# Wide attention on eight cores: two heads on the two halves of the rows, softmax sums inverted as a whole on the vector engine, no copies of operands

## The chip, the cores and the metric

The program runs on all eight cores of one Trainium2 chip. Each core works on one sequence of the batch (512 positions of 128 features) and does not talk to the others. The metric is the time of one execution in device microseconds, taken on the slowest core. All rows are of core 3, the slowest core of the profiled execution.

The engines have short names: PE is TensorE (matmuls), PEld its weight loads, DVE is VectorE, ACT is ScalarE, POOL is GpSimd, SP is SyncE, which here only issues transfers.

## The reference

Eight blocks follow one another, each adding to the residual `x`: attention in patches, a product-key feed-forward layer, **wide attention**, the product-key layer again, attention, a linear layer, attention, a linear layer. The change touches the wide attention alone:

```python
def _L0_attn_b_ref(x, kernel, WO):          # x is the layernorm of the residual
    B, S, D_IN = (2, 256, 128)
    H, D_HEAD = (16, 64)
    b, s, _ = x.shape                        # s = 512 here
    q = jnp.einsum('bsm,hmd->bhsd', x, kernel[0])
    k = jnp.einsum('bsm,hmd->bhsd', x, kernel[1])
    v = jnp.einsum('bsm,hmd->bhsd', x, kernel[2])
    scale = jnp.float32(1.0 / (d * d * h))
    scores = jnp.einsum('bhsd,bhtd->bhst', q, k) * scale
    attn = jax.nn.softmax(scores, axis=-1)
    out = jnp.einsum('bhst,bhtd->bhsd', attn, v)
    out = jnp.transpose(out, (0, 2, 3, 1)).reshape(b, s, d * h)
    return jnp.einsum('bsf,fm->bsm', out, WO[0])
```

So there are 16 heads of 64 features, and for each head a 512 x 512 matrix of scores, its softmax over the keys and its product with the values.

## The kernel before

Each block is a stage: a Python function that records one program for each engine. Engines run their programs in order, and wait for one another by semaphores alone. `wide_attention` holds the stage in question; nothing else is touched. There is no scheduler: the order of the work is the order of the calls in the step loops, written out by hand, and differs from engine to engine.

The 16 heads are taken as 8 **pairs** (`PAIRS`). The stage starts with the layernorm (`Norms`; L764 on POOL, L769 on DVE), transposes the result and projects the pairs 0 and 1. Then comes a loop of 10 **steps** of four quarters (`u` = 0 to 3). In step s the exponentials of pair s are made, the row maxima of pair s+1, the projections of pair s+2, and the values of pair s-1 are weighed and its sums inverted.

- Precision: queries and keys are split into a first part (rounded, type fp32r) and a second part, the rest. `first_part` (ACT, L1524) writes the one, `second_part` (DVE, L1607) the other, one head at a time, on 64 rows. `q_ab` holds both parts of a head's queries one under the other on 128 rows, `k_aa` the first part of its keys twice; the second copies are made by `copy_first_part` (ACT, L1530).
- `scores_for_max` (PE, L1715): one 128-row product for each head and each 128 queries, 8 for a pair, in two banks in turn; `maximum` (DVE, L1612) reduces each. `turn_maxima` (PE, L1728) transposes the 8 maxima, `max_row` (DVE, L1620) takes them out, and SP sends them by a transfer (L1504) to row 64 of `q_am`.
- `scores_for_exp` (PE, L1743 and L1744): two products for each head and 128 keys; the second has 65 rows, of which the last is the maximum times the -1 in `k_b1`. ACT takes the exponential (L1545).
- POOL adds the four blocks of exponentials of a head (L1492 to L1496).
- `weigh_values` (PE, L1758): v times the exponentials, in fp32, both heads on the two halves of the output rows.
- Softmax sums: `add_sums` (PE, L1774), copy by ACT (L1550), `turn_sums` (PE, L1783) so that the 1024 sums lie on 128 rows and 8 columns, `invert_sums` (DVE, L1624) on 128x8, `spread_reciprocals` (PE, L1791) back to 128x512, and `normalise` (DVE, L1630) with a copy of the weighed values made by ACT (L1556).
- `project_out` (PE, L1801) adds all pairs in one bank; DVE adds the result to `x` (L1675).

A matmul in fp32 shows as two instructions in the profile, one in fp32r as one.

## Time and profile before

| | |
|---|---|
| times of the runs | 493.56 and 520.08 us (median 506.82) |
| profiled execution, its own time | 494.08 us |
| its span on core 3, first to last instruction | 492.3 us |
| around the span | 1.8 us |
| spans of the eight cores | 485.3 to 492.3 us |
| wide attention on core 3 | 117 to 263.2 us of the span |
| busy over the whole span | PE 86%, DVE 62%, ACT 54%, POOL 27% |

The shares are averages over eight stages with different limits. The wide attention is 30% of the span, and what the change is worth is read there. The two times lie 5% apart; the profiled execution agrees with the lower one.

### The profile page before, as it was taken

To read this page: it belongs to the slowest core of one execution; us is meant where nothing else is said; L and a number is where in the kernel's file an instruction comes from. 1 tells how busy PE (TensorE), PEld (TensorE's weight loads), DVE (VectorE), ACT (ScalarE), POOL (GpSimd) and SP (SyncE) were. 2 spreads that over 40 slices of the span, in tenths; PEclk is the share of its full clock that TensorE was granted. 3 is DMA by queue.
4 is the path that set the end of the run, shared out by engine and by line. 5 is a ranking of instruction groups with operands and counts; after the bars stand their busy time and mean duration, and the time that the engine had idled before them with its cause. 6 is when DMAs were issued, how large, how long until landed. Compare 5 with 4: busy or idle time off the path is not lost.

```text
span 492.3 us, 6321 instructions; the slowest of 8 cores (485.3 to 492.3 us)
## 1 busy us (share of the span) xinstructions
PE 425.5 (86%) x2210; PEld 240.5 (49%) x2210; DVE 304.1 (62%) x716; ACT 264.8 (54%) x490; POOL 131.0 (27%) x104
## 2 busy tenths in 40 slices
PE   6798785896778999999997768999999968999984
PEld 3465532694444555556554237954433354443332
DVE  3551369975585765666123999448899034899803
ACT  2353258541667677764431757144877514487740
POOL 3700165303016465466422762010000011000001
PEclk9855597889799999999998868995699979579999
DMA  4410250000000000000003000000000000000000
GB/s 101 103 19 3 54 119 0 1 1 2 0 0 2 1 0 2 2 0 2 0 1 70 6 2 0 1 0 0 3 1 3 1 0 0 3 1 2 1 1 21
DMA packets 14430, 6.50 MB, mean 13 GB/s; under 512 B 9056, under 2 KB 13792, under 8 KB 14400
## 3 DMA queue, kind: packets, MB, share of 16 engines
q1 hardware_dynamic: 13728, 4.66, 4.2%
q0 software_dynamic: 672, 1.45, 1.4%
q8 instruction: 18, 0.29, 0.2%
q14 instruction: 12, 0.10, 0.1%
HBM read 5.71 MB, written 0.26 MB: 12 GB/s over the span
## 4 chain that ended last, share of the span: by engine, by line
PE 67%; DVE 22%; ACT 5%; issue 2%; POOL 2%; DMA 1%; DVEq 0%; ACTq 0%; POOLq 0%
PE banks L597 9%; PE banks L1758 6%; PE banks L664 6%; DVE ffn_gate L1080 4%; PE banks L545 3%; PE banks L1743 3%; PE banks L1715 3%; PE banks L1744 3%; DVE ffn_cand L1057 3%; PE banks L1169 3%; PE banks L1703 3%; PE banks L1175 2%; DVE attn_rowmax L464 2%; PE banks L673 2%; DVE ffn_top L1055 2%
## 5 line engine op out<-in xcount | busy, mean ns | idle before, releaser
L464 DVE TENSOR_REDUCE attn_rowmax<-banks 128x1 f32<-128x512 f32 x128 | 81.2, 680 | 12.6 <-PE banks L597 12.2
L409 ACT ACTIVATE attn_probs<-banks 128x512 f32<-128x512 f32 x128 | 67.9, 603 | 22.2 <-PE banks L604 21.9
L764 POOL TENSOR_TENSOR norm_rstd<-norm_var_eps,power 128x4 f32<-128x4 f32 x8 | 9.1, 1140 | 229.2 <-DVE norm_var_eps L757 229.2
L1612 DVE TENSOR_REDUCE wide_rowmax<-banks 128x1 f32<-128x512 f32 x64 | 43.9, 691 | 32.1 <-PE banks L1715 31.7
L597 PE MATMUL banks<-attn_k_rows,attn_q_rows 64*128 64x512 f32 x128 | 61.1, 557 | 1.0 <-DVE attn_rowmax L464 0.6
L604 PE MATMUL banks<-attn_q_rows,attn_k_rows 64*128 64x512 f32 x128 | 57.5, 521 | 0.9 <-ACT attn_probs L409 0.9
L1545 ACT ACTIVATE wide_probs<-banks 128x512 f32<-128x512 f32 x64 | 36.8, 596 | 31.4 <-PE banks L1744 29.2
L597 PEld LDWEIGHTS banks<-attn_k_rows,attn_q_rows 64*128 64x128 f32 x128 | 25.4, 225 | 33.6 <-issue 21.7
L1492 POOL TENSOR_TENSOR wide_part_sums<-wide_probs 128x512 f32<-128x512 f32 x15 | 19.1, 1271 | 66.4 <-ACT wide_probs L1545 66.4
L1758 PE MATMUL banks<-wide_probs,wide_v 128*64 128x512 f32 x128 | 34.2, 616 | 0.0
L664 PE MATMUL banks<-attn_probs,spread_v_one 128*32 128x512 f32 x256 | 32.9, 602 | 0.0
L960 POOL TENSOR_TENSOR ffn_pair<-ffn_sim 128x2048 f32<-128x2048 f32 x8 | 30.1, 3774 | 4.6 <-ACT ffn_sim L991 4.6
L1169 PEld LDWEIGHTS banks<-ffn_diag,ffn_gate 128*128 128x128 f32 x256 | 29.7, 193 | 3.4 <-issue 1.9
L1169 PE MATMUL banks<-ffn_diag,ffn_gate 128*128 128x128 f32 x256 | 30.1, 276 | 1.1 <-DVE ffn_gate L1088 1.1
L1715 PE MATMUL banks<-wide_k_aa,wide_q_ab 128*128 128x512 f32 x64 | 27.0, 430 | 4.1 <-ACT wide_k_aa L1530 1.5
L1080 DVE SCALAR_TENSOR_TENSOR ffn_gate<-ffn_pair,ffn_best,ffn_gate 128x512 f32<-128x512 f32 x32 | 29.3, 971 | 0.0
L604 PEld LDWEIGHTS banks<-attn_q_rows,attn_k_rows 64*128 64x128 f32 x128 | 24.1, 208 | 8.4 <-issue 5.0
L1743 PE MATMUL banks<-wide_q_ab,wide_k_aa 128*128 128x512 f32 x64 | 26.4, 412 | 0.5 <-ACT wide_probs L1545 0.5
L1157 PE MATMUL banks<-ffn_xnT,ffn_w_wg 128*128 128x512 f32 x16 | 12.4, 867 | 15.0 <-DVE ffn_mlp_silu L1108 15.0
L1744 PE MATMUL banks<-wide_q_am,wide_k_b 65*128 65x512 f32 x64 | 25.4, 396 | 0.0
L732 PE MATMUL banks<-ident 128*128 128x512 f32 x30 | 18.8, 752 | 4.0 <-POOL ident L1882 1.5
L1016 ACT ACTIVATE ffn_gate<-ffn_pair,ffn_neg_best 128x512 f32<-128x512 f32 x32 | 20.4, 709 | 0.0
(251 smaller groups left out, 800.0 us busy)
## 6 DMA issues: line engine op xcount, KB each, us to landing
wide_w_q_whole<-in_L_attn_b_kernel_dram SPq DMA_DIRECT2D x1, 512.0 KB, 4.6
wide_w_k_whole<-in_L_attn_b_kernel_dram SPq DMA_DIRECT2D x1, 512.0 KB, 6.9
wide_w_wv<-in_L_attn_b_kernel_dram SPq DMA_DIRECT2D x1, 512.0 KB, 7.9
wide_w_wo<-in_L_attn_b_WO_dram SPq DMA_DIRECT2D x2, 256.0 KB, 6.8
lin_w_w<-in_L_ffn_W_dram SPq DMA_DIRECT2D x2, 256.0 KB, 4.3
attn_q_rows<-attn_maxT SPq DMA_DIRECT2D x32, 2.0 KB
x<-in_L_attn_a_x_dram SPq DMA_DIRECT2D x1, 256.0 KB, 2.9
ffn_w_wq<-in_L_ffn_Wq_dram SPq DMA_DIRECT2D x1, 256.0 KB, 4.3
```

Of the source, the lines that this page charges most:

```text
L409: act.activation(probs[:, slot, first:first + SEQ], ps_exp[(UNITS * step + unit) % 3], ACT.Exp, scale=D ** -0.5).then_inc(exp_done, 1)
L464: dve.tensor_reduce(rowmax[:, step % 2, u:u + 1], bank, AX.X, ALU.max).then_inc(max_done, 1)
L597: return pe.matmul(bank, q[:, tile(unit)], k, start=True, stop=True)
L604: return pe.matmul(bank, k[:, tile(unit)], q, start=True, stop=True)
L664: last = pe.matmul(pv_banks[group][32 * j:32 * (j + 1), :], lhs, probs[:, slot, SEQ * kt:SEQ * (kt + 1)], start=(kt == 0), stop=(kt == TIL ...
L1080: dve.scalar_tensor_tensor(gate[:, b, h, :], pair[:, n, h].rearrange("p a k -> p (a k)"), best[:, n, h, TOP - 1:TOP], gate[:, b, h, :], AL ...
L1169: last = pe.matmul(ps_gate[b][:, P * c:P * (c + 1)], gate[:, b, h, P * c:P * (c + 1)], diag[:, b, h, :], start=(h == 0), stop=(h == PK_HEA ...
L1612: dve.tensor_reduce(rowmax[:, pair % 2, unit:unit + 1], ps_max[unit % 2], AX.X, ALU.max)\
L1715: pe.matmul(ps_max[unit % 2], q_ab[:, pair % SLOTS, h, tile(t)], k_aa[:, pair % SLOTS, h, :], start=True, stop=True).then_inc(max_full, 1)
L1743: pe.matmul(bank, k_aa[:, pair % SLOTS, h, keys], q_ab[:, pair % SLOTS, h, :], start=True, stop=False)
L1744: pe.matmul(bank, k_b1[:, pair % SLOTS, h, keys], q_am[:, pair % SLOTS, h, :], start=False, stop=True)\
L1758: last = pe.matmul(ps_pv[D * j:D * (j + 1), :], v[:, kt, D * head:D * (head + 1)], probs[:, pair % 2, j, SEQ * kt:SEQ * (kt + 1)], start=( ...
```

## The change

The stage is written anew with the same pairs and the same three-pair pipeline.

- **Rows.** `part_a` and `part_b` hold the first and second parts of both heads of a pair, one head on rows 0 to 63, the other on rows 64 to 127. `first_part` and `second_part` are one instruction of 128 rows for a pair instead of two of 64. The copies (`copy_first_part`) are gone.
- **Scores for the maxima** are the product of the first parts alone, 64 rows for each head, the two heads right after each other on the two halves of the rows, into two neighbouring banks. One DVE reduction of 1024 columns (`maxima`) takes both. There is no second pair of banks: the next products wait for it.
- **Scores for the exponentials** are four products of 64 rows for each head: a with a, a with b, b with a, and the row of maxima with -1 (`max_rows` and `minus`, each 128 rows with zeros except on rows 0 and 64). Head alternates with head.
- **Sums** stay where `add_sums` put them, repeated over 64 rows; `invert_sums` inverts 128x512 of them on DVE in two halves, in quarters 1 and 2, before `max_row`. `turn_sums`, `spread_reciprocals`, `copy_sums` and `copy_out` are gone. `turn_maxima` now waits for both halves, as it writes the same bank.
- **POOL** adds exponentials block by block; its memsets wait for the layernorm (`xn_done`) instead of `rstd_done`.
- **The last pair** is weighed one quarter behind its exponentials, in a bank of its own; its sums are finished by PE (`add_last_sums`), and inverted, normalised and projected in four tiles. There are 8 steps instead of 10.

The core of the diff:

```diff
+        minus = s.sb("minus", [P, P], F32R)
+        max_rows = s.sb("max_rows", [P, 2, SEQ], F32R)
-        q_ab = s.sb("q_ab", [P, SLOTS, 2, SEQ], F32R)
-        q_am = s.sb("q_am", [D + 1, SLOTS, 2, SEQ], F32R)
-        k_aa = s.sb("k_aa", [P, SLOTS, 2, SEQ], F32R)
-        k_b1 = s.sb("k_b1", [D + 1, SLOTS, 2, SEQ], F32R)
+        part_a = {n: s.sb(f"{n}_a", [P, SLOTS, SEQ], F32R) for n in "qk"}
+        part_b = {n: s.sb(f"{n}_b", [P, SLOTS, SEQ], F32R) for n in "qk"}
...
+        ps_max = program.banks[:, 0:2 * SEQ]
+        ps_heads_max = [s.ps() for h in range(2)]
+        ps_exp = [s.ps() for h in range(2)]
...
+        def max_unit_at(step, u):
+            pair, t = (step + 2, 0) if u == 3 else (step + 1, u + 1)
+            return (pair, t) if pair < PAIRS else None
...
-            pool.wait_ge(norms.rstd_done, 1)
-            pool.memset(k_b1[D:D + 1, :, :, :].bitcast(F32), -1.0).then_inc(minus_set, 1)
+            pool.wait_ge(xn_done, TILES)
+            pool.memset(max_rows[:].bitcast(F32), 0.0).then_inc(minus_set, 1)
+            pool.memset(minus[:].bitcast(F32), 0.0).then_inc(minus_set, 1)
...
+            def maxima(pair, t):
+                dve.wait_ge(max_full, TILES * pair + t + 1)
+                dve.tensor_reduce(rowmax[:, pair % 2, :, t], ps_max.rearrange("p (h k) -> p h k", h=2),
+                                  AX.X, ALU.max).then_inc(max_done, 1)
...
+            def invert_sums(pair, tiles):
+                bank = ps_last_sums if pair == LAST else ps_misc
+                columns = slice(P * tiles.start, P * tiles.stop)
+                dve.wait_ge(sums_full, pair + 1)
+                if pair:
+                    dve.wait_ge(normed_done, TILES * pair)
+                dve.reciprocal(rsum[:, columns], bank[:, columns]).then_inc(rsum_done, tiles.stop - tiles.start)
...
+            def scores_for_max(pair, t):
...
+                if pair or t:
+                    pe.wait_ge(max_done, TILES * pair + t)
+                for h in range(2):
+                    last = pe.matmul(ps_heads_max[h], part_a["q"][rows(h), pair % SLOTS, tile(t)],
+                                     part_a["k"][rows(h), pair % SLOTS, :], start=True, stop=True)
+                last.then_inc(max_full, 1)
...
             def turn_maxima(pair):
-                pe.wait_ge(max_done, UNITS * (pair + 1))
+                pe.wait_ge(max_done, TILES * (pair + 1))
...
-                    pe.wait_ge(sumT_done, pair - 1)
+                    pe.wait_ge(rsum_done, TILES * (pair - 1))
...
+                for n, (k, q) in enumerate((("a", "a"), ("a", "b"), ("b", "a"), ("max", "max"))):
+                    for h in range(2):
...
+                        last = pe.matmul(ps_exp[h], left, right, start=(n == 0), stop=(n == 3))
```

The order of one full step on DVE before, from its first reduction on: the units of the next pair's maxima (`wide_rowmax`), `wide_normed` of the pair two back, the second parts of queries and keys, the row of maxima (`wide_maxT`) and the inverted sums (`wide_rsum`).

```order
L1612 TENSOR_REDUCE wide_rowmax<-banks 128x1 x3
L1630 TENSOR_TENSOR wide_normed<-banks,wide_outT 128x512
L1612 TENSOR_REDUCE wide_rowmax<-banks 128x1 x5
L1607 TENSOR_TENSOR wide_q_ab<-banks,wide_q_ab 64x512
L1620 CAST wide_maxT<-banks 8x128
L1607 TENSOR_TENSOR wide_q_ab<-banks,wide_q_ab 64x512
L1624 RECIPROCAL wide_rsum<-banks 128x8
L1607 TENSOR_TENSOR wide_k_b<-banks,wide_k_aa 64x512 x2
```

The same step on DVE in the change, from the second part of the queries in quarter 0 to the last piece of quarter 3:

```order
L1567 TENSOR_TENSOR wide_q_b<-banks,wide_q_a 128x512
L1572 TENSOR_REDUCE wide_rowmax<-banks 128x2
L1567 TENSOR_TENSOR wide_k_b<-banks,wide_k_a 128x512
L1588 RECIPROCAL wide_rsum<-banks 128x256
L1572 TENSOR_REDUCE wide_rowmax<-banks 128x2
L1588 RECIPROCAL wide_rsum<-banks 128x256
L1580 CAST wide_maxT<-banks 8x128
L1572 TENSOR_REDUCE wide_rowmax<-banks 128x2
L1594 TENSOR_TENSOR wide_normed<-banks,wide_rsum 128x512
```

The two inversions now stand behind the second part of the keys and ahead of the row of maxima; before, one small inversion stood behind that row.

PE before, from the weighed values of quarter 2 to the end of a step (L1728 is `turn_maxima`, L1691 the value projection that only the steps 0 to 3 have):

```order
L1758 MATMUL banks<-wide_probs,wide_v 64x512 x2
L1728 MATMUL banks<-ident,wide_rowmax 8x128
L1743 MATMUL banks<-wide_q_ab,wide_k_aa 128x512
L1744 MATMUL banks<-wide_q_am,wide_k_b 128x512
L1743 MATMUL banks<-wide_q_ab,wide_k_aa 128x512
L1744 MATMUL banks<-wide_q_am,wide_k_b 128x512
L1783 MATMUL banks<-ident,wide_sumT 128x128 x4
L1691 MATMUL banks<-wide_w_wv,wide_xnT 128x512
L1758 MATMUL banks<-wide_probs,wide_v 64x512 x2
L1791 MATMUL banks<-ident,wide_rsum 64x128 x8
```

The same place on PE in the change (L1727 are the weighed values, L1692 is `turn_maxima`, L1679 the products for the maxima, L1710 those for the exponentials):

```order
L1727 MATMUL banks<-wide_probs,wide_v 64x512 x2
L1692 MATMUL banks<-ident,wide_rowmax 8x128
L1679 MATMUL banks<-wide_k_a,wide_q_a 128x512 x2
L1710 MATMUL banks<-wide_q_a,wide_k_a 128x512 x2
L1710 MATMUL banks<-wide_q_b,wide_k_a 128x512 x2
L1710 MATMUL banks<-wide_q_a,wide_k_b 128x512 x2
L1710 MATMUL banks<-wide_max_rows,wide_minus 128x512 x2
L1656 MATMUL banks<-wide_w_wv,wide_xnT 128x512
L1727 MATMUL banks<-wide_probs,wide_v 64x512 x2
```

Every product of the last quarter stands behind `turn_maxima`, in both kernels; gone are the transposes of the sums and the spread reciprocals. The first instruction of the next step's exponentials follows after one more pair of L1679.

## Rows read from the trace of the kernel before

**Rows 1.** The page, part 4: the chain that ended last, share of the span by engine.

```profile
PE 67%; DVE 22%; ACT 5%; issue 2%; POOL 2%; DMA 1%; DVEq 0%; ACTq 0%; POOLq 0%
```

**Rows 2.** Windows from step to step: length, then busy us and instructions by engine, clock.

```profile
117.00:140.97 23.97, 14.44 (x38) 7.26 (x36) 17.53 (x29) 12.56 (x22) 4.80 (x3) 0.86 0.00 1
140.97:151.82 10.85, 8.69 (x34) 5.81 (x34) 8.57 (x13) 9.65 (x19) 4.52 (x4) 1.00 0.00 0
...
210.50:224.57 14.07, 14.07 (x74) 7.93 (x72) 9.23 (x15) 10.27 (x19) 7.75 (x7) 1.00 0.00 0
224.57:240.64 16.07, 16.07 (x97) 10.22 (x97) 7.30 (x12) 6.00 (x11) 8.47 (x7) 1.00 0.01 1
240.64:263.20 22.56, 20.94 (x131) 11.62 (x129) 4.51 (x10) 6.74 (x12) 5.31 (x5) 1.00 0.00 1
```

**Rows 3.** The chain that ended last, in order of time, within step 5: start, us, what.

```profile
215.93 1.01 PE banks L1758 x4
216.94 0.86 PE banks L1774 x4
217.80 0.88 PE banks L1703 x3
218.68 0.23 PE banks L1715
...
221.08 0.20 PE banks L1728
...
222.24 0.44 PE banks L1783 x4
...
223.69 0.87 PE banks L1791 x16
```

**Rows 4.** Groups by line: shapes, count, busy us, mean ns of one, idle before.

```profile
L1612 DVE TENSOR_REDUCE wide_rowmax<-banks 128x1 f32<-128x512 f32 x64 | 43.9, 691 | 32.1 <-PE banks L1715 31.7
...
L1607 DVE TENSOR_TENSOR wide_q_ab<-banks,wide_q_ab 64x512 fp32r<-64x512 f32 x16 | 11.0, 689 | 2.8 <-ACT wide_q_ab L1524 2.4
...
L1524 ACT ACTIVATE wide_q_ab<-banks 64x512 fp32r<-64x512 f32 x16 | 9.4, 587 | 1.3 <-PE banks L1703 1.1
...
L1620 DVE CAST wide_maxT<-banks 8x128 fp32r<-8x128 f32 x8 | 2.2, 279 | 2.8 <-PE banks L1728 2.8
...
L477 DVE RECIPROCAL attn_rsum<-banks 128x16 f32<-128x16 f32 x8 | 2.0, 246 | 23.2 <-PE banks L673 23.2
...
L1624 DVE RECIPROCAL wide_rsum<-banks 128x8 f32<-128x8 f32 x8 | 1.7, 208 | 18.9 <-PE banks L1783 18.9
```

**Rows 5.** Timeline of PE in a later attention stage, 64-row products on both halves.

```profile
356.86 0.49 PE L597 MATMUL banks<-attn_k_rows,attn_q_rows 64*128 64x512 f32 x1
...
357.20 0.39 PE L597 MATMUL banks<-attn_k_rows,attn_q_rows 64*128 64x512 f32 x1
357.20 0.39 PE L604 MATMUL banks<-attn_q_rows,attn_k_rows 64*128 64x512 f32 x1
```

**Rows 6.** Line L769 by tile: ns min/median/max of one, first and last start.

```profile
L769 DVE TENSOR_SCALAR lin_xn<-x,norm_mean_var,norm_rstd x8: 339/342/346, 400.9 to 486.1; 128x128 f32<-128x128 f32 x8
...
L769 DVE TENSOR_SCALAR wide_xn<-x,norm_mean_var,norm_rstd x4: 327/1448/2757, 119.6 to 122.5; 128x128 f32<-128x128 f32 x4
```

**Rows 7.** Timeline of POOL at the start of the wide attention.

```profile
119.58 2.65 POOL L1512 MEMSET wide_k_b<- 1x3072 f32 x1
```

**Rows 8.** Timeline of PE in the first feed-forward stage: start, us, idle before.

```profile
84.28 2.08 PE L1157 MATMUL banks<-ffn_xnT,ffn_w_wg 128*128 128x512 f32 x2 [3.93 <-DVE ffn_mlp_silu L1108]
```

**Rows 9.** Windows of 2 us there; the number after POOL is the granted clock.

```profile
82.00:84.00 2.00, 0.00 (x0) 0.00 (x0) 1.93 (x7) 1.97 (x3) 0.00 (x0) 0.63 0.00 0
84.00:86.00 2.00, 1.72 (x2) 0.84 (x3) 1.97 (x11) 0.69 (x2) 1.69 (x2) 0.50 0.00 0
```

**Rows 10.** The chain in the patch stage: a transfer of maxima, start and us.

```profile
20.84 3.63 DMA patch_q_rows<-patch_maxT
```

**Rows 11.** Transfers by line: engine, count, size, median us from issue to landing.

```profile
out_dram<-x SPq DMA_DIRECT2D x1, 256.0 KB, 2.3
```

More of the change, by code:

```diff
@@ L1527, in copy_first_part @@
[L1527 to L1531 removed]
+                act.activation(part_a[n][:, pair % SLOTS, :], bank_of(n, pair), ACT.Copy).then_inc(a_done[n], 1)
             def copy_v(n):
@@ L1672, in _ @@
-            dve.wait_ge(y_full, 1)
-            for half in range(2):
-                tiles = slice(2 * half, 2 * (half + 1))
-                dve.tensor_tensor(x[:, tiles, :], x[:, tiles, :],
-                                  ps_q[:].rearrange("p (t d) -> p t d", t=TILES)[:, tiles, :], ALU.add)\
-                    .then_inc(x_ready, 2)
+            second_part("q", 0)
+            for t in range(TILES):
+                maxima(0, t)
+                if t == 0:
+                    second_part("k", 0)
@@ new lines, in _ @@
+            max_row(0)
+            second_part("q", 1)
+            second_part("k", 1)
+            maxima(1, 0)
+            for step in range(PAIRS):
+                for u in range(TILES):
+                    if max_unit_at(step, u) is not None:
+                        maxima(*max_unit_at(step, u))
+                    if u < 2 and step + 2 < PAIRS:
+                        second_part("qk"[u], step + 2)
+                    if u in (1, 2) and step:
+                        invert_sums(step - 1, slice(2 * (u - 1), 2 * u))
+                    if u == 2 and step + 1 < PAIRS:
+                        max_row(step + 1)
+                    if u == 3 and step:
+                        normalise(step - 1, slice(0, TILES))
@@ L1679, in _ @@
+            for t in range(TILES):
+                invert_sums(LAST, slice(t, t + 1))
+                normalise(LAST, slice(t, t + 1))
+                if t == 2:
+                    add_out(0)
+            add_out(1)
         @s.tensor
@@ L1730, in scores_for_exp @@
[L1730 to L1745 removed]
+                    pe.wait_ge(v_done, 3)
+                else:
+                    pe.wait_ge(rsum_done, TILES * (pair - 1))
@@ L1761, in weigh_values @@
+                for h in range(2):
+                    head = 2 * pair + h
+                    last = pe.matmul(pv_bank(pair)[rows(h), :], v[:, kt, D * head:D * (head + 1)],
+                                     probs[:, pair % 2, h, kt, :], start=(kt == 0), stop=(kt == TILES - 1))
                 if kt == TILES - 1:
@@ L1766, in add_sums @@
                 pe.wait_ge(ones_set, 1)
+                pe.wait_ge(part_done, 2 * (pair + 1))
+                pe.wait_ge(maxT_done, min(pair + 2, PAIRS))
                 for h in range(2):
-                    pe.wait_ge(part_done[h], pair + 1)
-                if pair:
-                    pe.wait_ge(normed_done, pair)
-                else:
-                    pe.wait_ge(maxT_done, 2)
-                for h in range(2):
-                    last = pe.matmul(ps_misc[D * h:D * (h + 1), :], ones[:], part_sums[:, pair % 2, h, :],
+                    last = pe.matmul(ps_misc[rows(h), :], ones[:], part_sums[:, pair % 2, h, :],
@@ new lines, in project_out @@
+            def project_out(pair, tiles):
+                if pair == 0:
+                    pe.wait_ge(b_done["q"], PAIRS)
+                    pe.wait_ge(b_done["k"], PAIRS)
+                    pe.wait_ge(v_done, 2 * FIRST_V)
+                for t in tiles:
+                    pe.wait_ge(normed_done, TILES * pair + (t + 1 if pair == LAST else TILES))
+                    last = pe.matmul(ps_y[t // 2][:, tile(t % 2)], normed[:, pair, tile(t)], wo[:, pair, :],
+                                     start=(pair == 0 and t % 2 == 0),
+                                     stop=(pair == LAST and t % 2 == 1))
+                    if pair == LAST:
+                        last.then_inc(y_full, 1)
@@ L1817, in _ @@
             values(0)
-            for unit in range(UNITS):
-                scores_for_max(0, unit)
-                if unit == 1:
-                    values(1)
-                if unit in (3, 5):
-                    projection("qk"[unit // 5], 1)
+            scores_for_max(0, 0)
+            values(1)
+            scores_for_max(0, 1)
+            projection("q", 1)
+            scores_for_max(0, 2)
+            projection("k", 1)
+            scores_for_max(0, 3)
             turn_maxima(0)
```

394 lines of the change are left out of this document (150 added, 244 removed).

## The prediction

> **What bounds the kernel now.** I read the page's chain first: two thirds of it is PE [rows 1]. Then I cut the span where the wide attention's steps begin [rows 2]. The stage lasts from 117 to 263.2 us. In steps 5 and 6, and the same holds from step 1 on, PE is busy without a gap and the clock is full, while in step 5 DVE works 9.2, ACT 10.3 and POOL 7.8 of 14.07 us. So a step costs what PE has to do. In the chain of step 5 the pieces are [rows 3]: weighed values 1.01 us in each of four quarters, sums 0.86, two projections of 0.88, one 512-column fp32r product every 0.23 us (24 of them, 8 for maxima and 16 for exponentials), turned maxima 0.20, turned sums 0.44, spread reciprocals 0.87. That makes 4.04 + 0.86 + 1.76 + 5.5 + 0.20 + 0.44 + 0.87 = 13.7 of 14.07.
>
> **What the change takes from PE.** In the later attention, two 64-row products on the two halves of the rows start at the same moment, 357.20, the pair 0.34 us after the pair before [rows 5]. I take it that this holds here: the 8 products for the maxima become 4 slots of 0.23 us, and the 32 half-row products for the exponentials 16 slots, as many as before. Gone are 0.92 + 0.44 + 0.87 = 2.2 us; the switch from fp32 to row halves costs 0.1 each quarter. PE's own work is 12.0 us a step. The copies leave ACT, which was not the bound; POOL's additions stay the same in number.
>
> **What it puts on DVE, and where.** A step has 4 reductions of 1024 columns. A cast of 128 columns takes 0.279 us, an operation of 512 columns 0.689 [rows 4]: 1.07 ns a column and 0.142 us fixed, so 1.22 us each. Then two second parts and one normalisation of 0.69, a row of maxima of 0.28, and two inversions of 256 columns. The inversion decides. Its rows are 8 columns in 0.208 us and 16 in 0.246 [rows 4]. By their difference a column costs 4.75 ns; with the 0.142 us fixed, the row of 16 gives 6.5 ns and the row of 8 gives 8.25. With 8.25 the 16 columns would take 0.274, so I stay below: 5.5 ns, half an inversion H = 0.165 + 1.41 = 1.57 us, with ends 1.39 (4.75 ns) and 1.81 (6.5 ns). DVE's work is then 4.9 + 2.1 + 0.3 + 3.1 = 10.4 us, below PE's 12.0. But it stands in one chain.
>
> The Trainium skill ("VectorE: DVE Perf Modes", section "First, the fixed hardware budget") says that the reciprocal is an iterative division with a repeat count of 8, and gives the engine 0.96 GHz. If that is 8 cycles a column, the estimate is 8.3 ns and H = 2.27 us; the rows of 8 and 16 columns lie between this rule and one cycle a column.
>
> **The chain of one step**, from its first product (steps 1 to 5). Quarter 0 on PE: 0.34 + 4 x 0.23 = 1.27, values 1.01, projection 0.88: 3.2 us. Quarter 1: 1.27 + 1.01 + sums 0.86 + projection of the keys 0.88 = 4.0, so 7.2. In DVE's order the first inversion stands behind the second part of these keys, though the sums are ready 0.9 us earlier: ACT's first part 0.6 and DVE's second part 0.7 pass first. Then H, a reduction 1.2, H. `turn_maxima` waits for both halves: it is free at 7.2 + 0.6 + 0.7 + 1.2 + 2H + 0.4 for four hand-overs between engines (an estimate from gaps of up to 0.1 us) = 10.1 + 2H = 13.2 us. PE comes there at 7.2 + 1.27 + 1.01 = 9.5 and **waits 3.7 us**, with all of quarter 3 queued behind it, and ACT and POOL behind that. Then 0.2 for the turn, 2.3 for quarter 3 and 0.1: the step lasts 12.7 + 2H = 15.85 us, where step 5 took 14.07 [rows 2]: +1.8. (Steps 1 to 3 carry a value projection more, in both kernels.) Five steps: **+9.0 us** (72.75 us before, by their starts 151.82 and 224.57).
>
> **The transfer of the maxima** starts 0.3 us after the turn and is needed 2.6 us after it; before, four more products, the turned sums and the spread reciprocals lay between. It fits if it lands within 2.3 us. A transfer of maxima on the chain took 3.63 us, beside weight loads [rows 10]; a store of 256 KB lands in 2.3 [rows 11]. I take 2.3, as nothing else is moving, and price nothing; at 3.63 it costs 1.3 us a step, unless the clock is low there, since the products that cover it then take longer.
>
> **The clock.** PE has had no such pause in this stage. In the feed-forward stage it waited 3.93 us, and the granted clock went from full to half (2.4 to 1.2 GHz): 0.63 in the window in which it fell, 0.50 in the next, and a pair of instructions took 2.08 us [rows 8, 9]. A wait of 3.7 us in each of five steps should do the same. The low stretch then lies on quarter 3 and the next quarter 0, which are on the chain. Between 84.28 and 86 us at least 1.7 us of work ran low, and the prologue of the wide attention, with mean clock 0.86 over 24 us, was low for 6.7 us [rows 2, 9]. I take 2.6 us of low work for each wait, of which half is lost: 1.3 us, times five **+6.5 us** (0 if it never falls, 8.5 at 1.7 each).
>
> **The start and the two ends.** The layernorm's four pieces run from 119.6 to 122.9 us, one of them for 2.76 us, beside POOL's memset of 2.65 us; in another stage a piece takes 0.34 [rows 6, 7]. The memsets now wait for the layernorm: -2.0 us. In the rest of the prologue, four reductions of 1.22 us that cannot overlap their products (0.4 us each) replace eight of 0.69, and the copies go: -0.2, give or take 2. Step 0 has no inversion: turn at 7.65, then 2.5: 10.2 for 10.85, **-0.65**. Step 6 has output projections in place of the others, of 1 us each (8 instructions of 128 columns; four of that size take 0.44 [rows 3]); its sums are ready at 6.6, then 2H + 1.25 to 11.0, then 0.2 + 1.0 + 3.1 with two projections and no maxima: 15.4 for 16.07, **-0.65**. Step 7 with the end: PE works 15.8 us without a stop, its last sums are ready at 16.85; four tiles of an inverted quarter (0.87), a normalisation (0.29) and 0.08 between, and the additions to `x`, take 6.1: 22.95 for 22.56, **+0.4**.
>
> **The sum.** -2.2 - 0.65 + 9.0 + 6.5 - 0.65 + 0.4 = +12.4 us on the profiled execution's own 494.08 us (span 492.3): **506.5 us**, 2.5% slower. The median of the two runs shown is 506.82 because one of them took 5% longer; 493.56 and 494.08 are the level I compare with, so a time near that median is a slowdown here. A measurement of this kernel can tell about 2% from no change.
>
> **Rivals.**
> - *The clock holds.* The wait is there but not long or regular enough for a fall. For it: PE is otherwise fully busy, and 2.2 us of idle time in step 0 (8.69 busy of 10.85) left the clock at 1.00 [rows 2]. Against: the 3.93 us. It gives 494.1 + 5.9 = 500.0, and up to 503 if the transfer is then late.
> - *The inversion is dearer*, 8.25 ns a column by the row of 8 [rows 4]: H = 2.25, and 14 times H lies on the path (ten halves in steps 1 to 5, two in step 6, four quarters at the end): 14 x 0.68 = +9.5, 516.0. The skill's repeat count of 8 would come to the same place.
> - *The inversion is as cheap as any pass of DVE.* The rows of few columns may be start-up alone. At 1.07 ns, H = 0.41: the steps are 13.5 us, PE waits 1.4 and the clock holds. 494.1 + 5.9 - 14 x 1.16 = 483.8, and +1.3 where PE's own work sets steps 6 and 7: 485.1, 1.8% faster. Without a fall of the clock the change breaks even at H = 1.15, 3.9 ns a column. Against it: 0.208 to 0.246 for 8 columns more.
> - *The halves don't run side by side* as here they feed long accumulations. Each quarter grows by 1.2 us, three of four on the chain, and in steps 0, 6 and 7 nearly all: 529. Against: the rows of the later attention.
>
> **Chances.** Forecast 0.47 (its own range 502 to 512), clock holds 0.24, dearer inversion 0.08, cheap inversion 0.13, no halves 0.03, something unnamed 0.05. The range takes in the forecast, the held clock with H at 1.39 (14 x 0.18 = 2.5 below 500) and most of the dearer inversion: 496 to 517. It leaves out the cheap inversion and 529. Slower by over 2% begins at 504: most of the forecast, the dearer inversion and 529: 0.55. Within 2%: most of the held clock, the low end of the forecast and most of the cheap inversion: 0.36. Faster by over 2% (under 484): 0.09.
>
> **What would show it.** In the profile after, RECIPROCAL of 128x256 at 1.4 to 1.8 us; the turned maxima waiting on it 3 to 4 us in each of steps 1 to 5; the granted clock at 0.5 for some us after each wait; half-row products starting in pairs every 0.23 us; the layernorm of this stage in 1.4 us or less; steps of 16 to 17.5 us. I am wrong if the inversion is under 0.8 us, if PE reaches the turn after DVE has finished, or if another wait (the single pair of maxima banks, the transfer) comes ahead of the inversions.

## The result and the profile after

The changed kernel takes 524.0 us (median of 11 runs, 522.3 to 537.6) against 517.2 for the kernel before (10 runs, 492.8 to 523.5). On the runs that can be compared the ratio is 1.060, with an interval of 1.057 to 1.062. Forecast were 506.5 us and a range up to 517: the direction was right, the size was more than twice what I gave, 29 us for 12.4.

The ratio compares the low level of before, 492.8 to 494.8 us, whose profiled execution has no core below a mean granted clock of 0.87, with runs of the change in which some cores had stretches at a clock of 0.81. In the profiled execution the cores 2, 3, 6 and 7 spend 239 to 241 us behind the wide attention, in stages that the change does not touch, where the cores 0, 1 and 5 spend 227 to 230. The profile after, cores 0 to 3 and their mean granted clock:

```profile
core 0: 506.7 us, clock 0.862
core 1: 509.7 us, clock 0.847
core 2: 521.9 us, clock 0.803
core 3: 521.2 us, clock 0.806
```

On core 2 a window in a later attention stage reads 0.81 where core 0 reads 1.00 (the number after POOL's count); first core 0, then core 2:

```profile
380.00:400.00 20.00, 19.18 (x119) 6.70 (x119) 16.71 (x35) 14.97 (x30) 0.00 (x0) 1.00 0.01 2
```

```profile
380.00:400.00 20.00, 19.64 (x113) 6.90 (x111) 17.34 (x34) 13.71 (x27) 0.00 (x0) 0.81 0.01 2
```

So I split the 29 us. A later run of the changed kernel in which every core had a mean clock of 0.84 or more took **514.2 us**; such runs of the kernel before took 493.1 to 494.8. Against 493.6 that is 1.042: **some 20.6 us belong to the change**, the rest to which cores were slowed. By cores the same: the median span of cores at 0.84 or more is 510.4 us in the first runs (29 cores) and 510.1 in the later ones (21), against 489.7 (48 cores) for before.

**Where the 20 us are.** Core 0 of both kernels, cut at the turned maxima of each pair (L1692, before L1728). The rows are step 2, later steps to step 6, each from turn to turn, and step 7 with the end; the clock is the number after POOL's count. First before, then after:

```profile
160.25:175.12 14.87, 14.87 (x76) 8.15 (x75) 9.24 (x16) 10.69 (x20) 7.68 (x6) 1.00 0.01 2
...
204.86:218.86 14.00, 14.00 (x73) 7.87 (x72) 9.24 (x16) 10.19 (x19) 7.68 (x6) 1.00 0.01 1
218.86:233.28 14.42, 14.42 (x83) 8.53 (x82) 8.59 (x15) 7.78 (x14) 7.67 (x6) 1.00 0.01 1
233.28:261.10 27.82, 26.16 (x175) 15.72 (x173) 5.71 (x13) 8.41 (x15) 7.64 (x6) 1.00 0.00 1
```

```profile
160.30:178.90 18.60, 15.06 (x70) 6.17 (x69) 10.34 (x10) 6.14 (x11) 7.47 (x6) 0.91 0.00 0
...
197.40:216.80 19.40, 15.86 (x70) 6.78 (x69) 10.34 (x10) 6.14 (x11) 7.48 (x6) 0.85 0.00 1
216.80:235.60 18.80, 15.27 (x67) 6.89 (x68) 10.31 (x10) 5.54 (x10) 7.49 (x6) 0.83 0.00 1
235.60:251.30 15.70, 14.42 (x78) 7.09 (x79) 9.12 (x8) 4.34 (x8) 6.62 (x6) 0.89 0.01 2
251.30:279.30 28.00, 24.99 (x141) 12.76 (x140) 10.56 (x16) 5.43 (x10) 5.87 (x5) 0.97 0.00 1
```

PE was busy without a gap at full clock [rows 2]. Now it stands idle 3.5 us in each of the steps 1 to 5, and the clock's mean in the steps 2 to 6 is 0.83 to 0.91. The chain shows why; core 0, step 4 from the projection of the keys on, and the start of the quarter behind the turn:

```profile
209.98 0.91 PE banks L1668 x3
...
210.91 0.61 ACT wide_k_a L1524
...
212.15 1.75 DVE wide_rsum L1588
213.90 1.08 DVE wide_rowmax L1572
214.98 1.67 DVE wide_rsum L1588
216.65 0.14 issue
216.78 0.37 PE banks L1692
217.16 0.72 PE banks L1679 x2
217.88 1.71 PE banks L1710 x7
219.59 1.90 PE banks L1727 x4
```

From the keys' projection to the turned maxima there is only ACT's first part, the start of DVE's second part, the two half inversions and the reduction between them, as forecast. Behind the turn everything runs at half speed: 1.90 us for weighed values that take 1.01. By windows of 2 us, the clock after POOL's count:

```profile
214.00:216.00 2.00, 0.00 (x0) 0.00 (x0) 2.00 (x2) 0.00 (x0) 1.43 (x2) 1.00 0.00 0
216.00:218.00 2.00, 1.22 (x5) 0.90 (x7) 0.99 (x3) 0.00 (x0) 0.00 (x0) 0.61 0.00 0
218.00:220.00 2.00, 2.00 (x10) 0.96 (x10) 1.15 (x1) 0.38 (x1) 0.00 (x0) 0.50 0.01 2
220.00:222.00 2.00, 2.00 (x6) 0.50 (x4) 0.41 (x1) 0.71 (x2) 1.71 (x2) 0.50 0.00 0
222.00:224.00 2.00, 2.00 (x12) 1.18 (x10) 1.49 (x2) 0.29 (x1) 0.79 (x1) 0.69 0.03 8
```

The groups that answer to [rows 4] and [rows 6], on core 0: reductions of 1024 columns, inversions of 256 and of 128, and the turn with what ended its idle time (19.0 us in six waits: 3.54 in each of the steps 1 to 5 and 1.27 in step 6):

```profile
L1572 DVE TENSOR_REDUCE wide_rowmax<-banks 128x2 f32<-128x1024 f32 x32 | 38.8, 1212 | 15.5 <-PE banks L1679 15.5
L1588 DVE RECIPROCAL wide_rsum<-banks 128x256 f32<-128x256 f32 x14 | 24.3, 1743 | 9.1 <-PE banks L1738 9.1
...
L1588 DVE RECIPROCAL wide_rsum<-banks 128x128 f32<-128x128 f32 x4 | 3.8, 951 | 2.7 <-PE banks L1751 2.7
L1692 PE MATMUL banks<-ident,wide_rowmax 128*8 128x128 f32 x8 | 2.6, 320 | 21.2 <-DVE wide_rsum L1588 19.0 <-DVE wide_rowmax L1572 2.3
```

```profile
L769 DVE TENSOR_SCALAR wide_xn<-x,norm_mean_var,norm_rstd x4: 344/347/352, 116.9 to 117.6; 128x128 f32<-128x128 f32 x4
```

### The profile page after: what moved, and what is told of

Same layout as the page of the kernel before. It is cut to its first block, busy times and chain, and to the rows that moved or that the text cites. A ratio compares the mean times of both kernels' runs of the same rounds, so it can differ in the third digit from the quotient of the medians.

```text
span 521.9 us, 6180 instructions; the slowest of 8 cores (506.7 to 521.9 us)
## 1 busy us (share of the span) xinstructions
PE 441.9 (85%) x2186; PEld 235.2 (45%) x2186; DVE 309.6 (59%) x678; ACT 228.0 (44%) x426; POOL 127.4 (24%) x106
## 4 chain that ended last, share of the span: by engine, by line
PE 65%; DVE 24%; ACT 5%; issue 2%; DMA 1%; POOL 1%; DVEq 0%; POOLq 0%
PE banks L597 9%; PE banks L664 7%; PE banks L1727 6%; PE banks L1710 5%; DVE wide_rsum L1588 5%; DVE ffn_gate L1080 3%; PE banks L545 3%; PE banks L1169 3%; PE banks L732 3%; DVE ffn_cand L1057 3%; DVE wide_rowmax L1572 3%; PE banks L1668 2%; PE banks L1679 2%; PE banks L1656 2%; PE banks L673 2%
## 5 line engine op out<-in xcount | busy, mean ns | idle before, releaser
L604 PE MATMUL banks<-attn_q_rows,attn_k_rows 64*128 64x512 f32 x128 | 60.1, 554 | 0.8 <-ACT attn_probs L409 0.8
L1572 DVE TENSOR_REDUCE wide_rowmax<-banks 128x2 f32<-128x1024 f32 x32 | 38.8, 1211 | 16.0 <-PE banks L1679 16.0
L1513 POOL TENSOR_TENSOR wide_part_sums<-wide_part_sums,wide_probs 128x512 f32<-128x512 f32 x28 | 35.0, 1270 | 35.7 <-ACT wide_probs L1537 35.6
L1727 PE MATMUL banks<-wide_probs,wide_v 128*64 128x512 f32 x128 | 37.8, 680 | 0.0
L664 PE MATMUL banks<-attn_probs,spread_v_one 128*32 128x512 f32 x256 | 36.6, 665 | 0.0
L1588 DVE RECIPROCAL wide_rsum<-banks 128x256 f32<-128x256 f32 (+1 forms) x18 | 28.1, 1566 | 11.8 <-PE banks L1738 9.1
L1169 PEld LDWEIGHTS banks<-ffn_diag,ffn_gate 128*128 128x128 f32 x256 | 32.7, 210 | 2.8 <-issue 1.9
L1169 PE MATMUL banks<-ffn_diag,ffn_gate 128*128 128x128 f32 x256 | 32.9, 293 | 0.7 <-DVE ffn_gate L1088 0.7
L1510 POOL TENSOR_TENSOR wide_part_sums<-wide_probs 128x512 f32<-128x512 f32 x16 | 20.1, 1275 | 54.5 <-ACT wide_probs L1537 54.5
L732 PE MATMUL banks<-ident 128*128 128x512 f32 x30 | 21.6, 853 | 3.7 <-POOL ident L1841 1.5
L1692 PE MATMUL banks<-ident,wide_rowmax 128*8 128x128 f32 x8 | 2.5, 308 | 21.3 <-DVE wide_rsum L1588 19.0
L1016 ACT ACTIVATE ffn_gate<-ffn_pair,ffn_neg_best 128x512 f32<-128x512 f32 x32 | 20.4, 707 | 0.0
```

What stands on the lines that cost most here:

```text
L604: return pe.matmul(bank, k[:, tile(unit)], q, start=True, stop=True)
L664: last = pe.matmul(pv_banks[group][32 * j:32 * (j + 1), :], lhs, probs[:, slot, SEQ * kt:SEQ * (kt + 1)], start=(kt == 0), stop=(kt == TIL ...
L732: pe.matmul(bank, ident[:], ident[:].unsqueeze(1).to_broadcast([P, TILES, P]), start=True, stop=True)
L1169: last = pe.matmul(ps_gate[b][:, P * c:P * (c + 1)], gate[:, b, h, P * c:P * (c + 1)], diag[:, b, h, :], start=(h == 0), stop=(h == PK_HEA ...
L1513: last = pool.tensor_tensor(part, part, p[:, kt, :], ALU.add)
L1572: dve.tensor_reduce(rowmax[:, pair % 2, :, t], ps_max.rearrange("p (h k) -> p h k", h=2), AX.X, ALU.max).then_inc(max_done, 1)
```

## The experiments

Twelve kernels were run, on three chips, four on each. Since the clock of 0.81 strikes cores of any kernel, each has two measures: the median of whole runs, and the median span of the cores with a mean clock of 0.84 or more. Their number is in brackets; on the first chip (518.6 before) nearly no core had that clock, and medians of two or four cores are weak.

| kernel | runs, median us | before, same chip | cores at 0.84 or more | before, same chip |
|---|---|---|---|---|
| changed, again | 524.6 | 522.7 | 510.1 (21) | 489.7 (48) |
| 8 columns inverted | 508.8 | 518.6 | 479.0 (4) | 487.3 (2) |
| four fillers | 529.9 | 518.6 | 498.2 (4) | 487.3 (2) |
| three fillers | 519.2 | 518.4 | 499.2 (28) | 489.3 (70) |
| inverted twice | 549.8 | 518.4 | 535.5 (25, see below) | 489.3 (70) |
| head by head | 524.5 | 522.7 | 510.4 (22) | 489.7 (48) |
| before, memset moved | 510.1 | 522.7 | 489.0 (36) | 489.7 (48) |
| sums turned on the way | 528.2 | 518.6 | none | 487.3 (2) |
| sums as before | 516.4 | 522.7 | 493.0 (40) | 489.7 (48) |
| maxima turned first | 512.1 | 518.6 | 488.7 (2) | 487.3 (2) |
| the same, again | 503.4 | 518.4 | 485.8 (36) | 489.3 (70) |
| the same, with a filler | 511.4 | 518.4 | 483.8 (40) | 489.3 (70) |

**The inversion's cost taken away.** `dve.reciprocal` gets 8 columns of each half, the last pair's four quarters included. The kernel leaves out the rest of the inversion: those columns hold 1.0, set once by POOL, so its output is not the reference's.

```diff
-                dve.reciprocal(rsum[:, columns], bank[:, columns]).then_inc(...)
+                few = slice(columns.start, columns.start + 8)
+                dve.reciprocal(rsum[:, few], bank[:, few]).then_inc(...)
```

> The changed kernel with each inversion cut to its first 8 columns (the rest of the inverted sums is preset to 1.0 once), so nearly all of the inversion's time leaves DVE and every wait, order and product stays. Left out: most of the inversion. Theory A, the inversions on the chain to the turned maxima are the cost and the clock falls are their consequence: the wait of the turned maxima falls from 3.5 us to 1 us or less, the granted clock stays at 1.00 through the stage, a step lasts 13 to 13.5 us instead of 18.5, the stage ends near 250 us and the whole takes 478 to 486 us, ratio 0.96 to 0.98. Theory B, half-row products, the one pair of maxima banks or the later transfer are the cost: the time stays above 500 us. Theory C, only half of the slowdown comes from this stage and the granted clock of 0.81 between 290 and 467 us on four cores has nothing to do with the inversions: the stage ends near 250 us, but those cores still show 0.81 and the slowest core takes 12 to 15 us more than the others.

Measured: ratio 0.985 (0.981 to 0.988), where the changed kernel is above 1. The inversion takes 0.200 us, and no wait for an inversion is left at the turn, only 2.3 us for reductions. In the profiled execution all eight cores had the clock of 0.81, for which the 508.8 us stand and the ratio is a little above what was expected. On the four cores of a high clock the median span is 479 us, some 31 below the changed kernel (510.1 on another chip) and 8 below the kernel before: the inversion costs more than the change loses, and the rest of the change gains some of it back. Theory A holds; B had over 500 us, but its waits are not there, and the kernel before has 518.6 on this chip. A half stands for C: the 0.81 is there without any inversion on the chain.

```profile
L1590 DVE RECIPROCAL wide_rsum<-banks 128x8 f32<-128x8 f32 x18 | 3.5, 200 | 11.8 <-PE banks L1740 9.1 <-PE banks L1753 2.7
L1694 PE MATMUL banks<-ident,wide_rowmax 128*8 128x128 f32 x8 | 2.3, 290 | 2.7 <-DVE wide_rowmax L1573 2.3
```

**The cost doubled.** Each inversion of pairs 0 to 6 runs twice.

```diff
+                if pair < LAST:
+                    last.then_inc(twice, 1)
+                    dve.wait_ge(twice, 2 * pair + tiles.stop // 2)
+                    last = dve.reciprocal(rsum[:, columns], bank[:, columns])
```

> The changed kernel with every inversion of pairs 0 to 6 done twice, one after the other. Measured so far: an inversion of 256 columns takes 1.74 us, two of them stand on the chain to the turned maxima in each of steps 1 to 6. Theory: 6 times 3.4 us, +20.5 us and the wait of the turned maxima grows from 3.5 to 7 us; the loss by the clock stays as it is, or grows by at most 0.5 us a step, as the low stretch begins with the end of the wait. Cores at a clock of 0.80 or more: 530 to 534 us, where the changed kernel has 510. If part of the inversion lay under other work, less than 14 us.

Measured: 545.2 to 551.1 us. Its falls are longer, so even a core without the 0.81 has a mean clock near 0.83; the 25 cores between 0.80 and 0.84 have a median of 535.5 us, +25.4 where 20 to 24 was expected. Step 1, whose wait comes before the first of the falls behind an inversion, grew from 16.0 to 19.8 us (core 3 below), by more than the 3.4 us of two more inversions: they lie on the chain whole. The steps 2 to 6 grew by 3.9 us on average; their clock is 0.79 to 0.83, so the fall costs a little more after a longer pause.

```profile
145.60:165.40 19.80, 12.51 (x66) 5.80 (x66) 13.16 (x11) 6.32 (x12) 9.82 (x8) 0.95 0.00 1
165.40:188.20 22.80, 15.57 (x69) 6.61 (x70) 13.85 (x12) 6.14 (x11) 7.49 (x6) 0.80 0.00 0
188.20:211.60 23.40, 16.12 (x70) 6.84 (x70) 13.85 (x12) 6.14 (x11) 7.48 (x6) 0.79 0.00 1
```

**The pause filled.** Products of no use, ahead of the turned maxima; waits and inversions stay.

```diff
+                    if u == 2 and 1 <= step < PAIRS - 2:
+                        pe.wait_ge(b_done["k"], step + 3)
+                        keep_clock_up(pe, ps_proj["k"], ident, 4)
```

> The changed kernel with four filler products in steps 1 to 5, issued ahead of the turned maxima into the free projection bank of the keys, so that TensorE works through the wait; the inversions and their chain are untouched. If the pause itself makes the granted clock fall: the clock stays at 1.00 from 160 to 245 us, quarter 3 takes 2.3 us instead of 4 or more, a step lasts 16 to 17 us instead of 18.8, and the stage ends 8 to 12 us earlier, at 266 to 272 us. If the clock falls for another reason, the step stays at 18.5 us or grows. For the 0.81 clock after 290 us: if it follows from the falls in this stage it is gone too and the whole takes 495 to 500 us; if it does not, it is 508 to 514 us.

> The changed kernel with three filler products ahead of the turned maxima in steps 1 to 5, where the earlier run had four, which took 4.42 us at a clock of 0.81 and so outlasted the wait of 3.5 us. Four cost nothing at full clock and took the cores at a clock of 0.84 or more from 510.4 to 499.7 us. Three take 2.7 us at full clock and 3.3 at 0.81: if they hold the clock, cores at 0.84 or more end at 498 to 501 us and the slow ones at 519 to 523 instead of 526; if the last 0.8 us without work are enough for a fall, 503 to 511.

With four: ratio 1.022 (1.018 to 1.025), on a chip where 28 of 32 cores had a mean clock below 0.84; the other four have a median of 498.2 us (the 499.7 of the expectation above is one of the four). At a clock of 0.81 the four fillers take 4.42 us and push the turn back. With three, on another chip: 499.2 us on 28 cores, the profiled execution 503.96 us with every core at 0.865 or more, against 514.2 for the changed kernel in such a run. From step 1 on the clock holds to the last turn; the fall at the start of the stage, of which more below, is still there. The inversions still end the wait. Core 3, from turn to turn, steps 2 and 4 to 6:

```profile
161.70:178.60 16.90, 16.17 (x75) 6.86 (x75) 10.34 (x10) 6.14 (x11) 7.51 (x6) 1.00 0.00 0
...
195.60:212.60 17.00, 16.24 (x75) 6.97 (x75) 10.34 (x10) 6.14 (x11) 7.51 (x6) 1.00 0.01 2
212.60:228.60 16.00, 15.23 (x73) 6.70 (x73) 10.24 (x10) 5.54 (x10) 7.51 (x6) 1.00 0.00 0
228.60:242.80 14.20, 12.89 (x78) 6.70 (x79) 9.05 (x8) 4.34 (x8) 6.59 (x6) 1.00 0.01 2
```

So it is the pause that lets the clock fall. This run parts the 20.6 us: **11 us are the clock** of the steps 1 to 6 (510.1 to 499.2), **10 us the wait and the rest** (499.2 to 489.3), the fall at the start among them.

**The halves.** Only the order of two loops is turned, so that four products of one head are issued, then four of the other.

```diff
-                for n, (k, q) in enumerate((("a", "a"), ("a", "b"), ("b", "a"), ("max", "max"))):
-                    for h in range(2):
+                for h in range(2):
+                    for n, (k, q) in enumerate((("a", "a"), ("a", "b"), ("b", "a"), ("max", "max"))):
```

> The changed kernel with the order of the score products for the exponentials turned: all four products of the first head, then all four of the second, so that no two products on the two row halves follow each other; nothing else changes. If the halves run side by side in the changed kernel, this undoes it: eight products take 1.85 us instead of 0.93, +0.9 us a quarter, of which three of four lie on the chain of a step; some 25 to 30 us slower than the changed kernel. If they don't run side by side there, no difference (within 3 us).

A miss: 510.4 us for 510.1, and a run with every core at 0.84 or more took 514.8. The edit doesn't undo what it was to undo. In this kernel's trace, core 0, at half clock, the starts of the two products of each kind (first and last) are 0.0 to 0.2 us apart:

```profile
L1710 PE MATMUL banks<-wide_q_a,wide_k_a x2: 625/708/791, 180.6 to 180.6; 64*128 64x512 f32 x2
...
L1710 PE MATMUL banks<-wide_q_b,wide_k_a x2: 625/625/625, 181.0 to 181.2; 64*128 64x512 f32 x2
...
L1710 PE MATMUL banks<-wide_q_a,wide_k_b x2: 625/625/625, 181.4 to 181.6; 64*128 64x512 f32 x2
```

The second head's first product starts with the first head's, though three products were issued between them. The halves do run side by side, here and in the changed kernel (eight products in 0.93 us); what the kernel would cost without it, this run could not say.

**The memset alone**, in the kernel before.

```diff
-            pool.wait_ge(norms.rstd_done, 1)
+            pool.wait_ge(xn_done, TILES)
             pool.memset(k_b1[D:D + 1, :, :, :].bitcast(F32), -1.0).then_inc(minus_set, 1)
```

> The kernel before with one part of the change alone: POOL's memset of the minus ones waits for the layernorm's pieces. Predicted: the piece of 2.76 us shrinks to 0.3 and the layernorm to 1.1 to 1.4 us, the start of the stage is 2.0 us shorter, the whole 1 to 2.5 us faster (ratio 0.995 to 0.998). The rival: the memset now delays the first products that need the minus ones, and nothing is gained.

The pieces take 0.346 us each, and on core 1 the stage's way from there to its four value projections behind the turn is 14.7 us for 17.5. Cores at 0.84 or more: 489.0 for 489.7. From the first piece to its end the stage is 2.8 us shorter on core 1 (140.3 for 143.2) and on core 2, but only 1.6 on the cores 3, 6 and 7 and not at all on core 0, and by the median of cores 0.7 us arrive at the end, below what I expected; where the rest goes stays open. Its ratio, 1.035 (1.027 to 1.042), says nothing on the edit: it sets runs with cores at 0.81 (in the profiled one the cores 4 and 5) against two of before without any.

**The sums by other ways**, the rest as changed: first with the sums coming out turned, then by the whole way of the kernel before.

```diff
+                for t in range(TILES):
+                    for h in range(2):
+                        n = 8 * (2 * t + h)
+                        last = pe.matmul(ps_misc[:, n:n + 8], part_sums[:, pair % 2, h, tile(t)], ones[:, 0:8],
+                                         start=True, stop=True)
```

> The changed kernel with the whole inversions of pairs 0 to 6 replaced: the sums come out of TensorE already turned (the part sums are the left operand, 8 columns of ones the right one), DVE inverts 8 columns, TensorE spreads them by eight products of 128 columns, as the kernel before does, and ScalarE copies them out. The last pair keeps its four inverted quarters. TensorE then has some 13 us of work a step, DVE 7.5 us. Theory A: no wait over 1 us at the turned maxima, clock 1.00, steps of 13 to 13.5 us, stage end at 251 to 256 us, the whole at 482 to 489 us, faster than both kernels. If something other than the inversions costs the time: above 500 us.

> The changed kernel with only the sums of pairs 0 to 6 taken back to the way of the kernel before: ScalarE copies them, TensorE turns them (0.44 us), DVE inverts 8 columns, TensorE spreads them (0.87 us), ScalarE copies the spread ones out. Halves side by side, no copies of parts, and the end stay as changed. TensorE then has 13.3 us of work a step and DVE 7.5. If the whole inversion is what makes the change slow: no wait over 1 us at the turned maxima, steps of 13.3 to 14 us at full clock, 10 to 12 us less in the stage than in the kernel before; 480 to 487 us on cores at a mean clock of 0.87, 505 to 510 us where before takes 515. If the rest of the change costs too, it is no faster than the kernel before.

Both missed. The first: 1.018 (1.015 to 1.022), with no core at 0.84 or more to compare. Its eight products of 8 columns were to be short, but the operand of 128 columns behind each is not: 16 instructions in 1.88 us of the chain where the clock is full, 2.2 at 0.81, twice the 0.86 that they replace. The second has no pause and a full clock, yet is 3.3 us slower than the kernel before, 493.0 for 489.7. Its steps 3 to 5, core 2:

```profile
172.50:187.90 15.40, 15.16 (x89) 7.19 (x89) 7.14 (x9) 7.17 (x13) 7.54 (x7) 1.00 0.01 1
187.90:203.30 15.40, 15.17 (x90) 7.19 (x90) 7.14 (x9) 7.18 (x13) 7.55 (x7) 1.00 0.01 2
203.30:217.60 14.30, 14.08 (x87) 6.86 (x88) 7.05 (x9) 6.58 (x12) 7.52 (x7) 1.00 0.01 1
```

PE has 15.2 us of work where before had 14.9. So with the sums as before, the 64-row halves save PE next to nothing: a quarter's scores take 0.43 (maxima) + 0.93, 5.4 us a step, as many as the 24 products of 0.23 before [rows 3]. All that the change takes from PE is the turning and spreading of the sums: 0.44 + 0.87 us before [rows 3], and 0.63 + 1.02 here, where two more switches of form come with them. The steps are not the whole of it: step 0 is 13.2 us from turn to turn on this core where the kernel before has 10.9, step 1 12.6 for 14.7.

**The turned maxima first.** They go to a maxima bank instead of the bank of the sums, so the turn waits for no inversion; on DVE, their copy and then the inversion stand ahead of the second part.

```diff
-                else:
-                    pe.wait_ge(rsum_done, TILES * (pair - 1))
-                pe.transpose(ps_misc[0:2 * TILES, 0:P],
+                pe.transpose(ps_heads_max[0][0:2 * TILES, 0:P],
...
-                pe.wait_ge(maxT_done, min(pair + 2, PAIRS))
+                if pair:
+                    pe.wait_ge(rsum_done, TILES * pair)
```

> The changed kernel with the turned maxima in the first maxima bank instead of the bank of the sums, so that they wait for the reductions but no longer for the inversions; on DVE the copy of the turned maxima and the inversion go ahead of the second part. All inversions stay whole, 3.5 us a step. If the cost is where the inversions stand and not how long they are: the waits of 3.5 us go, the clock stays at 1.00, a step lasts 13.5 to 14.6 us, the stage ends at 252 to 260 us and the whole takes 486 to 497 us. If DVE's work itself bounds the step (10.9 us and hand-overs), the step stays above 16 us and the wait moves to the first product for the next maxima.

> The version with the turned maxima ahead of the inversions, once more, for cores at a high clock, of which the first run had two (486.5 and 490.8 us), and as the pair to the one with a filler at the start. Expected: 487 to 491 us on those cores, 0 to 3 us below the kernel before on the same chip, steps of 13.0 to 14.0 us at full clock, and no clock of 0.50 between 150 and 240 us.

> The version with the turned maxima ahead of the inversions, plus one filler product at the start of the stage, after the last product for pair 0's maxima, where TensorE otherwise waits 1.2 us and the granted clock falls (0.50 from 132 to 134 us in the changed kernel, four value products in 3.33 us where the kernel before takes 1.97). If the filler holds the clock there, the stage's start is 1.0 to 1.4 us shorter than in the version without it. Against the kernel before: cores at a clock of 0.84 or more 486 to 490 us (before 489.8), the slow ones 7 to 9 us below those of before; ratio 0.98 to 0.995.

First run: ratio 0.986 (0.982 to 0.991). Again, on another chip: 485.8 us on 36 cores for 489.3 of before, and its best run 490.2 for 493.6. The inversions of 256 columns are as long as ever (1735 ns in the median, 1743 on average in the changed kernel), and every wait of the turned maxima now ends with a reduction. They are not quite free: with 8 columns inverted the few cores at a high clock had 479.0 us, of which 3 us are the four quarters at the end of the stage (0.95 us each for 0.20). The steps, core 3:

```profile
157.50:171.80 14.30, 13.53 (x69) 6.00 (x69) 10.14 (x10) 6.14 (x11) 7.49 (x7) 1.00 0.00 0
...
200.50:214.20 13.70, 12.68 (x68) 5.79 (x68) 10.11 (x10) 5.54 (x10) 7.56 (x7) 1.00 0.01 1
214.20:227.70 13.50, 12.81 (x77) 6.69 (x78) 8.91 (x8) 4.16 (x8) 7.08 (x7) 1.00 0.01 2
```

With one filler product ahead of pair 0's turn the four value projections behind it take 1.72 us where the changed kernel's took 3.33 (the chain of core 0, first changed, then filled), and the cores fall to **483.8 us** (40 cores), 5.5 below the kernel before, 1.1%; expected were 486 to 490.

```profile
131.78 3.33 PE banks L1656 x4
```

```profile
132.19 1.72 PE banks L1656 x4
```

Runs: 511.4 for 518.4. This version is 5% below the changed kernel by cores, and 1.1% below the kernel before, less than the 2% that a comparison of runs can tell; the 40 and 70 cores at a high clock tell it.

**The changed kernel again.**

> The changed kernel unchanged, once more, on one chip and in one call with the kernel before, to settle how much of the 29 us belongs to the change. In the first runs the cores of the changed kernel fell in three groups by mean granted clock: 0.84 to 0.86 with spans of 507 to 512 us, 0.80 with 520 to 522, 0.76 with 532 to 536; those of the kernel before (first chip's profile and seven runs beside the last experiments) in 0.87 to 0.89 with 485 to 492 and 0.78 with 513 to 517. If the level of 0.81 comes by itself, cores of the same group differ by +20 us at every level and the kernel before also shows a middle group near 500 us. If the change calls the level of 0.81 forth, its cores without it are rarer than those of the kernel before on the same chip.

Cores of 0.84 or more 510.1 us, of 0.79 to 0.84 519.5 (21 cores), below 531.6 (6); before has 489.7 (48), 508.4 (23), 520.8 (17). The same three groups in both, +20.4 in the first, +11 in the others, where the expectation had 20 at every level. So the level of 0.81 comes without the change too: on the first chip it was on all but two of 32 cores of the version with the maxima first, and on most of the kernel before. Cores without it were rarer in the changed kernel (21 of 48, for 48 of 88), which six runs can't make a finding of.

## Why the prediction was wrong

The prediction counts a step from its first product, so the measured values are cut there, on core 0: the steps 0, 1, 6 and 7 begin at 138.97, 149.75, 222.34 and 238.54 us before and at 136.95, 146.87, 239.27 and 255.57 after; the run with three fillers stands for what the clock does not touch. The start counts from the layernorm's first piece.

| part | predicted | measured |
|---|---|---|
| start | -2.2 | -0.9 (20.1 for 21.0) |
| step 0 | -0.65 | -0.9 (9.9 for 10.8) |
| steps 1 to 5, the wait | +9.0 | +10.4 (83.0 for 72.6) |
| clock behind five waits | +6.5 | +9.8 (9.4 and, in step 6, 0.4) |
| step 6 | -0.65 | -0.3 (15.9 for 16.2) |
| step 7 and end | +0.4 | +1.1 (23.7 for 22.6) |
| sum | +12.4 | +19.2 |

**Right: the wait.** The inversions stand on the chain as forecast, the turned maxima waited 3.5 us for 3.7, step 5 with the clock held lasted 16.0 for 15.85, and the transfer never showed on the chain. H was a little low: 1.74 us for 1.57. Ten halves make 1.7 us of it, more than the 1.4 that the row is off. That the step's length came out closer is luck in part: PE reached the end of the keys' projection 7.5 us into step 1 where I had 7.2, and the chain from there to the turn, with 0.34 us more of inversion in it, took 5.9 where I had 6.0. The rows of 256 and 128 columns give (1743 - 951) / 128 = 6.2 ns a column with 0.16 us fixed, nearer the upper end of [rows 4] than my 5.5. The Trainium skill ("VectorE: DVE Perf Modes", section "First, the fixed hardware budget") has a repeat count of 8 for the reciprocal; 6.2 ns is six cycles of its 0.96 GHz (an estimate), so the measurement lies below it.

**Failed: the clock term, mis-sized.** I took 2.6 us of low work for each wait, half of it lost: 1.3. It was 2.0. The windows above are low from 216.8 to over 222 us, past the quarter behind the turn and into the next. I had leaned on a stretch in which only 1.7 us of low work could be seen [rows 9]. The prologue's 6.7 us of low clock [rows 2], which stood beside it, was the better row. This is the largest miss, 3.3 of 6.8 us.

**Failed: the start.** I expected falls of the clock in steps 1 to 5 only. The layernorm gave the 2.0 us of the forecast and a little more: from its first piece to the first projection 2.9 us for 5.3. But the four reductions of 1.24 us can't overlap their products, so PE idles 1.3 us before pair 0's turn, and the clock falls there too: 3.33 us for the value projections that take 1.72 with a filler. From that turn to step 0's first product it is 5.9 us for 4.2 before. Core 0 is a favourable case, too: its way from the layernorm to the first turn is 14.2 us, on the seven other cores 15.1, so that their start gained next to nothing.

**Failed: the halves on PE.** I counted 0.92 us a step saved and 0.4 lost to switching; both together come to 0.1 saved. A quarter's scores take 1.36 us where I had 1.27, and this is most of the 0.3 us by which PE was late above; it showed in the whole as soon as the sums went back.

**The end** is 0.7 us over: four quarters of 0.951 us for 0.87 are 0.3 of it, the rest stays open.

**Outside the working:** the clock of 0.81 in later stages. It makes up 524 from some 514, and no step of mine had it. The 514 alone would have lain in the range, up to 517, though with 20.6 us for the 12.4 of the sum; the 524 lie outside it.

Of the rivals, the held clock (500.0) is what three fillers made, at 499.2 by cores and 504.0 by run. The dearer (8.25 ns a column) and the cheap inversion (1.07) fell with 6.2 ns. That the halves run side by side is settled by the starts; what the kernel would cost without it stays untested.

## What to carry to other kernels

Ask of a slow operation not how long it is but what waits behind it: 3.4 us of inversion a step cost 10 us of waits and 10 to 11 of clock when the turn of the maxima stood behind it and shared its bank; with the turn in another bank and ahead of it no turn waited for it, and the kernel was 24 us faster (485.8 for 510.1, on two chips whose kernel before agrees within 0.4). Price a pause of TensorE twice, once as idle time and once as the work behind it at half clock; where the pause can't go, a few products of no use in it gave 11 us back. And compare cores of like clock before believing a ratio of a few per cent.

## What the runs showed of the hardware

- An inversion (RECIPROCAL, f32 from PSUM) costs 6.2 ns a column, six times a reduction's 1.0 (1212 ns for 1024 columns, 691 for 512): 0.200 us for 8 columns, 0.951 for 128, 1.743 for 256.
- Products on the two halves of the rows start together even when issued four apart (180.6 and 180.6), and at full clock pairs follow one another by 0.23 us, as single products of 128 rows do [rows 3].
- An fp32 product with a left operand of 128 columns costs 0.23 us for 8 columns of output. In the version with turned sums the 112 instructions of this form keep the weight loads busy for 14.4 us and the products for 15.0, so the operand's load is the price.
- On core 0, five pauses of 3.5 us were each followed by 3.4 to 6.8 us at a granted clock of 0.50 and cost 2.0 us of time; with 2.7 us of the same pauses filled the clock stayed at 1.00. At the start of the stage it fell behind pauses of 0.4, 0.4 and 1.3 us; behind one of 1.3 us in step 6 it did not.
- Stretches at a clock of 0.81 come on some cores of any kernel: before, 489 us becomes 508, or 515 to 521. Their cause stays open: no run here tests it.
